# Cross output weights loaded one step sooner, query weights in four loads, and identity transposes behind two products

**Profile.** One profiled execution on the slowest core, in us unless ns is written; L12 is line 12 of the kernel. 1 busy time (PEld: TensorE's weight loads), 2 busy tenths in 40 slices (PEclk: granted clock), 3 DMA queues, 4 the chain that ended last, 5 costly groups with the idle time before them and its releaser, 6 DMA issues.

```text
span 1184.0 us, 26319 instructions
## 1 busy us (share of the span) xinstructions
PE 1149.0 (97%) x8794; PEld 948.5 (80%) x8794; DVE 970.4 (82%) x1601; ACT 874.6 (74%) x1890; POOL 761.1 (64%) x1064
## 2 busy tenths in 40 slices
PE   6899999999999999999999999999999879999998
PEld 4778888888888888888888888888887658588886
DVE  4778888888888888888888888888887878499997
ACT  5577777778777777777777777877777756387786
POOL 6998889888888888898888988888872200000000
PEclk9999999999999999999999999999999989899999
DMA  7135776666766667766677665677655899589990
GB/s 248 46 89 140 202 194 167 182 175 177 197 179 173 186 161 198 189 178 181 167 202 193 170 180 173 178 197 179 182 144 120 257 395 398 208 300 356 367 359 12
DMA packets 129327, 236.72 MB, mean 200 GB/s; under 512 B 15014, under 2 KB 42150, under 8 KB 128812
## 3 DMA queue, kind: packets, MB, share of 16 engines
q1 hardware_dynamic: 129196, 235.05, 67.1%
HBM read 140.87 MB, written 17.04 MB: 133 GB/s over the span
## 4 chain that ended last, share of the span: by engine, by line
PE 91%; DMA 2%; POOL 2%; SPq 2%; DVE 1%; ACT 1%; issue 1%; DVEq 0%; ACTq 0%; POOLq 0%
PE ps L1657 39%; PE ps L1521 19%; PE ps L1684 7%; PE ps L1714 7%; PE ps L1916 3%; PE ps L1919 3%; PE ps L1922 3%; DMA wo<-o_wt 1%; SPq L361 1%; PE ps L1937 1%; PE ps L1945 1%; PE ps L1941 1%; PE ps L1893 1%; PE ps L1832 1%; PE ps L1836 1%; PE ps L1829 1%
## 5 line engine op out<-in xcount | busy, mean ns | idle before, releaser
L1657 PE MATMUL ps<-w_text,cx_blocks 128*128 128x512 f32 x1974 | 488.2, 394 | 0.5 <-ACT v_first L827 0.5
L1657 PEld LDWEIGHTS ps<-w_text,cx_blocks 128*128 128x128 f32 x1974 | 366.9, 188 | 87.0 <-issue 9.4
L873 ACT ACTIVATE p<-ps,small 128x512 f32<-128x512 f32 (+2 forms) x400 | 272.2, 681 | 142.2 <-DVE small L1234 134.7
L1232 DVE TENSOR_REDUCE small<-ps 128x1 f32<-128x512 f32 (+2 forms) x384 | 258.8, 674 | 65.0 <-PE ps L1684 61.4
L1521 PE MATMUL ps<-ident,p 128*128 128x128 f32 x1584 | 207.9, 273 | 4.5 <-DVE pt L1226 2.3
L1521 PEld LDWEIGHTS ps<-ident,p 128*128 128x128 f32 x1584 | 184.1, 140 | 34.8 <-issue 7.4
L1234 DVE TENSOR_TENSOR small<-small 128x1 f32<-128x1 f32 x384 | 164.8, 429 | 13.2
L632 POOL TENSOR_TENSOR cx_blocks<-cx_sum,small 128x256 fp32r<-128x256 f32 x188 | 119.0, 633 | 87.7 <-PE ps L1657 74.0
L851 ACT ACTIVATE pt<-ps 128x512 f32<-128x512 f32 (+1 forms) x294 | 163.2, 590 | 10.8 <-PE ps L1521 10.4
L634 POOL TENSOR_TENSOR cx_blocks<-cx_sum,cx_blocks 128x256 fp32r<-128x256 f32 x188 | 147.1, 782 | 14.7
L1684 PE MATMUL ps<-k_stack,q_stack 96*128 96x512 f32 (+1 forms) x400 | 141.8, 434 | 0.7 <-DMA k_stack<-kt_hi 0.6
(11 more groups left out here) (259 smaller groups left out, 1904.5 us busy)
## 6 DMA issues: line engine op xcount, KB each, us to landing
expert<-experts SPq DMA_DIRECT2D x34, 1536.0 KB, 8.6
k_stack<-kt_hi SPq DMA_DIRECT2D x384, 128.0 KB, 2.5
cx<-ctx_t SPq DMA_DIRECT2D x48, 512.0 KB, 5.1
k_stack<-kt_lo SPq DMA_DIRECT2D x192, 128.0 KB, 2.5
codes<-codes SPq DMA_DIRECT2D x64, 256.0 KB, 3.2
code_scale<-code_scales SPq DMA_DIRECT2D x64, 256.0 KB, 4.1
scaled<-codes SPq DMA_DIRECT2D x64, 256.0 KB, 2.3
weight_q<-scaled SPq DMA_DIRECT2D x1, 4096.0 KB, 15.4
```

Source lines behind the costliest of these rows:

```text
L873: eng.activation(pb[:, lo:hi], score_bank(s, h)[:, lo:hi], exp, bias=(ngm if g == NG - 1 else nm[1 - par])[:, col:col + 1], accum_out=ls[1 ...
L1232: eng.tensor_reduce(ngm[:, h:h + 1], score_bank(s, h)[:, lo:hi], AX.X, ALU.max, negate=True).then_inc(e_gm, 1)
L1657: last = eng.matmul(ps_a[(p + i + 1) % 2][:, :], blk[:, i, a, c * P:(c + 1) * P], w_t[:, i, w, c * D:(c + 1) * D], start=(i in FRESH and c ...
```

**Starting point.**

| what | value |
|---|---|
| median of 3 runs | 1187.23 us (1186.8 to 1187.3) |
| the profiled execution | 1185.77 us, its span 1184.0 us |
| PE busy | 1149.0 us (97%) |
| DVE / ACT / POOL busy | 82% / 74% / 64% |
| chain that ended last | PE 91%, DMA 2% |
| `weight_q`, issued at 933.45 us, 4096 KB | lands 15.4 us later |
| `wo`, issued at 933.95 us, 1024 KB | lands 17.6 us later |
| `weight_k`, issued at 942.10 us, 4096 KB | lands 25.3 us later |
| DMA in 961 to 980 us | 385 to 395 GB/s |
| DVE busy in 970 to 980 us | 10.00 of 10 us |

**Reference program.**

```python
# cross attention (16 heads of 32), ends with an output projection
out = (txt_x + img_x).reshape(B, L, DIM)
x = x + linear(out, o_w, o_b)                       # o_w: 512 x 512, the kernel's wo

# self attention (16 heads of 128) on the normed rows
y = layernorm(x)
q = y @ (wq_codes * repeat(wq_scales, 32)) + bq     # 512 x 2048, 4 MB in fp32
k = y @ (wk_codes * repeat(wk_scales, 32)) + bk
v = y @ (wv_codes * repeat(wv_scales, 32)) + bv
x = x + (softmax(q k^T / sqrt(128)) v) @ (wo_codes * repeat(wo_scales, 32)) + bo

# mixture of experts on the normed rows
z = layernorm(x)
x = x + moe(z, gate(z))                             # 32 experts and 2 shared halves
```

**Modification.**

`wo` is loaded in step NG - 1, once the context buffer that it takes over is free, instead of behind the query weights. The query weights come in four loads of 1 MB with a semaphore each. The high part of the first block has a buffer of its own (at 112 KB, over `kt_hi`), and its first half is made between two stores of the cross attention. The load of the self attention's output weights, which overlaps that buffer, waits for the first projection. `self_low(1)` stands behind the norm. TensorE gets 16 transposes of the identity behind the `wo` product and 16 behind the self attention's output product; nothing reads their result.

```diff
+        first_hi = sb("first_weight_hi", 112 * KB, [P, DC, D], F32R)
...
+        def high_of(i):
+            return weight_hi[i % NWH] if i else first_hi
...
+                if s == NG - 1:
+                    eng.wait_ge(e_ab, 2 * (NG - 1) * NPOS)
+                    eng.dma_start(wo[:, :, :], wview(t["o_wt"])).then_inc(e_wo, 16)
                 if 1 <= s < NG:
                     load_next(s)
...
             eng.wait_ge(e_pp, 2 * (NG - 1) * NPOS)
-            load_matrix("q")
-            eng.dma_start(wo[:, :, :], wview(t["o_wt"])).then_inc(e_wo, 16)
+            def load_query_block(b):
+                eng.dma_start(self_block(weight, b), scaled[0:NWT].rearrange("(c b) p f -> p b c f", b=NB)[:, b]).then_inc(e_wlq[b], 16)
+
+            load_query_block(0)
+            for b in range(1, NB):
+                load_query_block(b)
...
-            eng.wait_ge(e_x1, 1)
+            eng.wait_ge(e_pj, 1)
             load_matrix("o")
...
                     store(g - 1, 15)
+                    eng.wait_ge(e_wlq[0], 16)
+                    eng.activation(first_hi[:, 0:CD, :], self_block(weight, 0)[:, 0:CD, :], copy)
                     store_attention(1)
...
             def self_high(i):
 
-                if i % NB == 0:
+                if i < NB:
+                    eng.wait_ge(e_wlq[i], 16)
+                elif i % NB == 0:
                     eng.wait_ge(e_wl[QKV[i // NB]], 16)
                 if i == NWH - 1:
                     eng.wait_ge(e_ap, 1)
-                elif i >= NWH:
+                elif i > NWH:
                     eng.wait_ge(e_pj, i + 1 - NWH)
-                eng.activation(weight_hi[i % NWH][:, :, :], self_block(weight, i), copy).then_inc(e_shi, 1)
-
-            self_high(0)
+                eng.activation(high_of(i)[:, :, :], self_block(weight, i), copy).then_inc(e_shi, 1)
+
+            eng.activation(first_hi[:, CD:, :], self_block(weight, 0)[:, CD:, :], copy).then_inc(e_shi, 1)
...
             self_low(0)
-            self_low(1)
             eng.wait_ge(e_xb, 1)
...
             center(yn[:, :], x1[:, :])
+            self_low(1)
...
+            def fill(n):
+
+                for _ in range(n):
+                    eng.transpose(ps[7][:, 0:P], ident[:, :], ident[:, :])
+
+            fill(16)
             eng.wait_ge(e_ln, 1)
...
+            fill(16)
             eng.wait_ge(e_ln, 2)
```

More of the change, by code:

```diff
@@ L239, in program @@
         e_cm = semaphore("codes_scaled")
-        e_wl = {n: semaphore(f"weight_loaded_{n}") for n in QKV + "o"}
+        e_wl = {n: semaphore(f"weight_loaded_{n}") for n in "kvo"}
+        e_wlq = [semaphore(f"weight_loaded_q{b}") for b in range(NB)]
         e_bias = {n: semaphore(f"bias_loaded_{n}") for n in QKV}
@@ L1391, in self_low @@
                 eng.wait_ge(e_shi, i + 1)
-                eng.tensor_tensor(self_block(weight_lo, i), self_block(weight, i), weight_hi[i % NWH][:, :, :].bitcast(F32),
+                eng.tensor_tensor(self_block(weight_lo, i), self_block(weight, i), high_of(i)[:, :, :].bitcast(F32),
                                   ALU.subtract).then_inc(e_slo, 1)
             self_low(0)
-            self_low(1)
             eng.wait_ge(e_xb, 1)
@@ L1823, in project @@
                 i = QKV.index(n) * NB + b
-                high, low = weight_hi[i % NWH], self_block(weight_lo, i)
+                high, low = high_of(i), self_block(weight_lo, i)
                 if i >= 2:
```

**Estimate beforehand.** TensorE was taken to bound the kernel but for a seam at 949 to 961 us. Of 5.3 us gained by the first projection 3.4 survive, plus 1.0 at the second norm: 4.4 us, giving 1182.9 us, range 1179.6 to 1185.8.

**Effect.** Change in run time: -0.48%.

The changed kernel took 1180.59 us (median of 5 runs, 1178.47 to 1182.83) against 1186.80 us for the kernel before in 5 runs. The ratio is 0.9952, with a 95% interval of 0.9941 to 0.9963: 4.4 to 7.0 us, or about 0.5%, faster. The profiled execution has a span of 1178.8 us; the span before was 1184.0 us.

The account below looks back on a forecast made before the run.

Parts of the forecast that it names:

- The product with wo: At the seam at 949 to 961 us: wo loaded a step sooner lets the product start near 949.0, 2.6 us gained.
- The clock in that product: Product with wo took 5.27 us where its matmuls would take 3.5; with the gap gone half is counted, 0.9 us.
- The 16 transposes in the first norm's gap: They fill the 2.35 us gap; if they hold the clock, the first projection takes 2.8 us, not 4.6: 1.8 us.
- The key weights: Landing 2.7 us sooner, near 964.7, they let the first key projection start near 969.8, not 973.2; 3.4 us survive.
- The second norm: A kept clock ends the first expert's product 2 us sooner; VectorE in the router until 1034.77 leaves about 1.0 us.

**Why the prediction was right, and where it was off.**

The forecast was 1182.9 us, within 1179.6 to 1185.8, and faster by over 0.2%. The measured 1180.59 us is in that range, with 6.2 us gained where 4.4 us were forecast.

The main cause of the outcome is twofold. First, a seam of TensorE between the cross and the self attention became 4.2 us shorter, and 3.55 us reached the end because at the same time the queue of weight loads behind it was relieved. Either part alone gave little: with only wo's load moved, 1.1 us were won up to the last value projection, and no gain could be measured in the time (ratio 0.9997, 0.9983 to 1.0012); with everything changed but one megabyte put back in the queue, 0.8 us were left there. Second, TensorE's clock stayed full behind the second norm, which brought 1.9 us more; with the 16 transposes of the identity there left out, whose result nothing reads, 1.7 us of it were lost. The trace's end came 5.9 us sooner; the 0.45 us that are left belong to the profiled execution of the kernel before, which took 144.10 us for the experts' last stretch where all seven other kernels took 143.5 to 143.7.

The steps of the forecast, one by one, with times counted from the last transpose of the cross attention where nothing else is said:

- The product with wo was forecast to start 2.6 us sooner. It did: 0.69 us after the last transpose instead of 3.25. Moving the load alone did not do it (2.90 us), since ScalarE then stores the transposed attention only behind the first high part; the order of the stores did. With wo sooner, the first high part behind the two stores and the second low part behind the norm, but one query load and the old buffer, the addition behind the product came at 4.75 us, against 4.46 in the changed kernel and 8.62 before.
- The clock in that product was counted for half, 0.9 us. It was full: eight matmuls took 3.67 us instead of 5.26, 1.6 us. It was full in every kernel that started the product within 0.7 us of the last transpose, and low in both that had TensorE idle for 2.6 to 2.9 us ahead of it.
- The 16 transposes in the first norm's gap were forecast to take 2.1 to 2.6 us and to hold the clock of the first projection, for 1.8 us (4.6 to 2.8). They took 1.91 us, and the projection did become 1.5 us shorter (2.90 us to the next one, 4.44 before), but not by them: with those transposes taken out it was as short, 2.89 us. What kept the clock there stays open. Nor would the clock have mattered at the end: in the kernel with one query load and no transposes this projection did take 4.27 us, and the first key projection came later only by the 0.98 us by which its weights landed later.
- The key weights were forecast to land 2.7 us sooner, for `wo`'s megabyte, at 964.7 us, and the first key projection to start near 969.8, so that 3.4 us survive. In the trace's own time they landed at 964.50 and it started at 969.46. But this execution's seam came 0.69 us later: counted from it, the weights landed 3.6 us sooner (15.45 us, 19.0 before) and the projection started 4.45 us sooner. That a load takes part of the seam's gain back was right; what the queue is relieved of was sized some 0.9 us too small, as the four query loads in place of one were counted for nothing.
- The prediction took this for the only place where a load binds. It missed the output bias of the self attention, for which VectorE had waited 1.37 us in the kernel before and waits 2.16 us now. That cut the gain from 4.45 to 3.55 us. With the bias loaded ahead of the output weights the wait was gone, and the last value projection came 1.26 us sooner. So it is luck that the 3.4 us forecast ahead of the second norm and the 3.55 us measured agree: two errors of about 1 us cancel.
- The second norm was counted as 1.0 us, with VectorE in the router until 1034.77 whatever the clock. This term was mis-sized, 1.9 us by the same traces: the router itself begins behind the gate's product, which took 1.92 us at the low clock and takes 1.08 us now, and the first product's earlier end also lets ScalarE split the third expert sooner, so that VectorE no longer waits for it (0.96 us before).

The relief of the queue is more than wo's megabyte. With wo's megabyte alone the output bias was added 2.66 us sooner, with the four query loads too 3.55 us; the megabyte put back beside the four loads cost 2.70 us. So four loads in place of one brought about 0.9 us, and 0.7 us in two other kernels with four loads. In 935 to 940 us the five kernels with four loads moved 353 to 400 GB/s, the three with one load 303 to 339. What in the single load is slower was not tested.

The Trainium skill, DMA: Bandwidth & Descriptors, section "Queues, rings and completion order", says that each DMA engine takes the descriptors of a ring in order. The traces agree: a load of 1 MB that nothing reads made the key, value and output weights and the output bias behind it land 2.7 to 2.8 us later, while the query weights ahead of it fed the second query projection as soon as without it (10.91 and 10.95 us).

**What to carry to other kernels.**

A gap of the busiest engine ahead of a queue that is full is worth only what the loads behind it allow: list every load between the gap and the end with the idle time that it ends, not only the first, and move bytes out of the queue together with the work. Small loads that gate much (a bias of 256 KB here) belong ahead of the large ones that are needed later; here that was worth 1.26 us at the last value projection, and the times could not tell it from nothing. Where an idle engine has lost its clock, look for the longest wait first, and leave each filling out once to see what it is worth: of two gaps of about 2.3 us here, filling one was worth 1.7 us and filling the other nothing.

**What the runs showed of the hardware.**

- An idle time of TensorE of about 2.3 us did not always cost the clock. The same gap of 2.35 us at the first norm was followed by a projection at the full clock where the engine had been busy ahead of it without a long wait (in the changed kernel without the first transposes), and by one at the low clock in the kernel before, where a wait of 2.92 us had ended 5.3 us before the gap began. With a gap of 2.63 us and no such wait it was low as well. Each is one execution, and what decides is not shown.
- At the second norm, all four kernels without identity transposes fell to the low clock (the gate's product took 1.74 to 1.92 us), and of the four with them three kept it (1.08 us) and one fell during it (1.18 us). The Trainium skill, TensorE: Matmul & The Clock Gate, section "Part 4: PE-mode transpose", holds that transposes do not count as busy time for the clock in the same way as matmuls. This case differs: 16 fp32 transposes of 128x128, 1.91 us of work in a gap of 2.3 us, kept the full clock in three executions of four, and the measurement decides.
- A wait for a load also cost the clock behind it: with the megabyte back in the queue TensorE idled 3.97 us, and the part that followed took 2.07 us instead of 1.19.
